# Two more items transposed by DMA instead of by the matrix engine, and a small DMA round trip moved into the sync engine's loop

## Chip, cores and metric

One NeuronCore of a Trainium2 chip runs the whole program. The metric is the device time of one execution in microseconds (us), as the median of three runs. Beside these runs one execution was profiled.

## The reference, cut to what matters

The input x has 2048 rows (tokens) of 512 float32 values. Two stages follow each other:

```python
# stage 1: a gated product, weights chosen by the token's expert (4 experts)
n = layernorm(x)
for e in range(4):
    g = silu(n @ ctx[e].T); u = n @ ctx[e].T          # the same matrix for both
    y = (g * u) @ ctx[e].T
    out = where(expert_of_token == e, y, out)
x = x + out
# stage 2: a product with a binarized weight
x = x + (layernorm(x) @ (sign(weight) * mean(abs(weight), axis=1)).T + bias)
```

The mean of a row's absolute weights is called alpha here (one value for each of the 512 outputs).

## The kernel before, in words

**Work.** The tokens are sorted by expert. Their rows lie in 16 tiles of 128 rows. A tile in which one expert ends and the next begins is worked once for each, so there are at most 19 **items** (a tile and an expert), numbered 0 to 18. Stage 1 goes by items, stage 2 by tiles.

**Stage 1 of item i.** VectorE (DVE) takes the statistics of the rows (`stats1`), GpSimd (POOL) makes the reciprocal root `rs1` (`constants1`), ScalarE (ACT) makes `h`, the rows less their mean (`norm1`, L402). The matrix engine (PE) needs `h` transposed, as a high part and a rest: `hT_hi` and `hT_lo`. There are two ways to it:

- Items below `FIRST_BY_DMA`: PE transposes `h` into a PSUM bank (`transpose1`, four instructions), ACT copies the high part out (`make_hT_hi`, L430), DVE subtracts it for the rest (`rest`, L645).
- Items from `FIRST_BY_DMA` on: ACT scales `h` by `rs1` to float16 (`make_part1_hi`, L421), DVE makes the rest in float16 (`make_part1_lo`, L665), the sync engine (SP) issues one DMA transpose of both 16-bit parts (`transpose_parts1`, L257), and ACT copies the result to `hT`, 128x1024 elements (L427). The buffers `parts1` and `parts1T` exist once each. So `transpose_parts1(j)` waits until `hT` of item j-1 has been copied out, and `norm1(j)` waits until DVE has read the `h` before it.

Then PE makes `product1` (12 matmuls into `ps_z`), ACT `make_silu` (L413), DVE `gate` (L688), PE transposes the gated rows (`transpose_g`), ACT and DVE split them (`make_gT_hi` L434, `rest`), PE makes `product2` (12 matmuls into `ps_y`), and DVE adds the rows (`residual`, L653). `product2(j)` waits for `residual(j-1)`, because there is one bank `ps_y`.

**Stage 2 of tile j** runs in the same loops, `LAG` = 5 items later: `stats2` (DVE, L658), `constants2` (POOL), `norm2` (ACT, L447), `make_part_hi` (ACT, L442), `make_part_lo` (DVE, L673), a DMA transpose (`transpose_parts2`, SP, L265), `product3_parts` (PE, L894, 8 matmuls), `scale_normed` (DVE, by `alpha2`), `finish` (POOL: an addition, then a scatter to DRAM). There are two `parts` and two `partsT`.

**Order.** Each engine has its program written out by hand and runs it in order. Numbers in brackets are item or tile:

```python
PE   body(i): product1(i); transpose1(i+1) if i+1 < FIRST_BY_DMA; product3_parts(i-6); product2(i-1); transpose_g(i)
ACT  body(i): make_silu(i); make_hT_hi(i+1); norm1(i+2); make_part1_hi(i+2) if i+2 >= FIRST_BY_DMA;
              make_gT_hi(i); norm2(i-4); make_part_hi(i-4); if i == 3: sum_weights(1); signs tail if i in (10, 12)
DVE  body(i): gate(i); rest hT(i+1) if i+1 < FIRST_BY_DMA; scale_normed(i-6); make_part1_lo(i+2) if i+2 >= FIRST_BY_DMA;
              signs if i in (3, 4); residual(i-1); stats2(i-4); rest gT(i); stats1(i+3); make_part_lo(i-4)
POOL body(i): constants1(i+2); finish(i-6); gathers; constants2(i-4); add_bias(i-4)
SP   loads; alpha write; alpha read; then for i from 5: transpose_parts2(i-5); transpose_parts1(i+2)
```

Parts whose tile or item does not exist yet are left out: stage 2 begins with body(4). "Signs" (L711) turns half of the weight into +-0.5 on DVE. `sum_weights` (L475) makes `row_abs`, the alphas, on ACT. They get to all 128 partitions by a round trip through DRAM: SP writes 512 single values (L245), waits, and reads them back as a broadcast to `alpha2` (L247).

Of the kernel before, what the change touches and what calls it, by code (L numbers as in the profile page):

```python
# [20 lines left out]
P = 128  # L21
LOG_P = 7
D = 512
KD = D // P
# [11 lines left out]
LAG = E + 1  # L36
LAST_ITEM, LAST_TILE = NI - 1, NT - 1
BY_DMA = NT - 1
UNIT = 2048.0
FIRST_BY_DMA = 7  # L40


def xattn_ffn(nc, x, token_ids, ctx_t, weight, weight_t, bias, out):
# [5 lines left out]
    with ctx:  # L49
        def sb(name, shape, dt=f32):  # L50
            return ctx.enter_context(nc.sbuf_tensor(name, shape, dt))

        def sem(name):
            return ctx.enter_context(nc.semaphore(name))
# [19 lines left out]
        alpha2 = sb("alpha2", [P, D])  # L74
        bias_bc = sb("bias_bc", [P, D])
        row_abs = sb("row_abs", [P, KD])
        alpha_dram = nc.dram_tensor("alpha_dram", (D,), f32).ap()
# [94 lines left out]
        s_row_abs, s_alpha_dram, s_alpha = sem("s_row_abs"), sem("s_alpha_dram"), sem("s_alpha")  # L172
# [34 lines left out]
        def z_scale(i):  # L207

            return (rs1_in if i < FIRST_BY_DMA else minus_in_unit)[:, i:i + 1]

# [6 lines left out]
        def has(j, n):  # L217

            return 0 <= j < n

        def at_least(eng, s, n):

            if n > 0:
                eng.wait_ge(s, n)
# [8 lines left out]
        @block.sync  # L233
        def _(sp):
            sp.dma_start(tid[:], token_ids.rearrange("(p c) -> p c", p=P)).then_inc(s_tid, 16)
            for w in range(E):
                if w in (2, 3):
                    sp.wait_ge(s_rows[w - 2], 16)
                sp.dma_start(raw[:, w], ctx_t[w].rearrange("(b p) d -> p b d", p=P)).then_inc(s_raw[w], 16)
            sp.dma_start(w_raw[:], weight.rearrange("(b p) d -> p b d", p=P)).then_inc(s_w_raw, 16)  # L240
            sp.dma_start(wt_raw[:], weight_t.rearrange("(b p) d -> p b d", p=P)).then_inc(s_wt_raw, 16)
            sp.dma_start(bias_bc[:], bias.partition_broadcast(P)).then_inc(s_bias, 16)
            sp.wait_ge(s_row_abs, KD)
            with nc.allow_non_contiguous_dma(reason="2 KB, once"):
                sp.dma_start(alpha_dram.rearrange("(b p) -> p b", p=P), row_abs[:]).then_inc(s_alpha_dram, 16)  # L245
            sp.wait_ge(s_alpha_dram, 16)
            sp.dma_start(alpha2[:], alpha_dram.partition_broadcast(P)).then_inc(s_alpha, 16)  # L247

            def transpose_parts1(j):

                n = j - FIRST_BY_DMA
                sp.wait_ge(s_part1_hi, n + 1)
                sp.wait_ge(s_part1_lo, n + 1)
                sp.wait_ge(s_hT_hi, j)
                if j == FIRST_BY_DMA:
                    sp.wait_ge(s_hT_lo, j)
                sp.dma_start_transpose(parts1T.bitcast(u16).rearrange("p (b t) -> p b t", t=P),  # L257
                                       parts1.bitcast(u16)).then_inc(s_parts1T, 16)

            def transpose_parts2(j):  # L260

                sp.wait_ge(s_part_hi, j + 1)
                sp.wait_ge(s_part_lo, j + 1)
                at_least(sp, s_m, j - 1)
                sp.dma_start_transpose(partsT[j % 2].bitcast(u16).rearrange("p (b t) -> p b t", t=P),  # L265
                                       parts[j % 2].bitcast(u16)).then_inc(s_partsT[j % 2], 16)

            for i in range(LAG, LAG + BY_DMA):
                if has(i - LAG, BY_DMA):
                    transpose_parts2(i - LAG)  # L270
                if has(i + 2, NI):
                    transpose_parts1(i + 2)
            for half in range(2):
                sp.wait_ge(s_scattered[half], 16 * (NT // 2))
# [3 lines left out]
        def _(pool):  # L278
# [28 lines left out]
            def power(j, mv, var, rs, s_stats, s_var, s_rs, unit=1.0):  # L307

                pool.wait_ge(s_stats, j + 1)
                g.tensor_scalar(var[:, j:j + 1], mv[:, j, 1:2], EPS, unit ** -2, ALU.add, ALU.mult)\  # L310
                 .then_inc(s_var, 1)
                pool.wait_ge(s_var, j + 1)
                g.tensor_tensor(rs[:, j:j + 1], var[:, j:j + 1], minus_half[:], ALU.pow).then_inc(s_rs, 1)  # L313

            def constants1(j):

                power(j, mv1, var1, rs1, s_stats1, s_var1, s_rs1, 1.0 if j < FIRST_BY_DMA else UNIT)
                if j >= FIRST_BY_DMA:
                    return
# [66 lines left out]
        def _(act):  # L386
# [8 lines left out]
            def norm1(j):  # L395
                tile = load(act, item_tile, j, NT - 1) if j > 0 else 0
                act.wait_ge(s_stats1, j + 1)
                if j <= FIRST_BY_DMA:
                    at_least(act, s_hT_ps, j)
# [583 lines left out]
```

## Time and profile before

| | |
|---|---|
| median of 3 runs | 173.9 us (173.34 to 174.0) |
| profiled execution | 173.28 us |
| its span in the trace | 171.4 us |
| PE busy | 159.4 us, 93% |
| DVE busy | 127.1 us, 74% |
| POOL busy | 107.0 us, 62% |
| ACT busy | 97.9 us, 57% |
| granted PE clock | full in 39 of 40 slices of the span |

The span is what the trace records; 1.9 us of the execution's time lie around it. PE means matmuls, PEld weight loads, SPq the queue of instructions of SP. "Issue to landing" is the time from the start of the instruction that issues a DMA until its semaphore is there.

### The profile page before, as it was taken

How to read it: one execution, taken by the hardware profiler on the slowest of the kernel's cores; microseconds unless marked ns; L12 is line 12 of the kernel's file. 1: busy time of each engine (PE TensorE's matmuls, PEld its weight loads, DVE VectorE, ACT ScalarE, POOL GpSimd, SP SyncE). 2: the span in 40 equal slices, each digit the busy share in tenths (PEclk: the TensorE clock that was granted, in tenths of full speed). 3: DMA queues.
4: the chain of work that ended last, by engine and by line, in shares of the span. 5: the costliest groups of instructions: out<-in, count | busy, mean ns of one | idle time of the engine just before them, and what ended most of it. 6: DMA issues, size and time to landing. Idle time of an engine off the chain costs nothing.

```text
span 171.4 us, 2860 instructions
## 1 busy us (share of the span) xinstructions
PE 159.4 (93%) x759; PEld 113.3 (66%) x759; DVE 127.1 (74%) x251; ACT 97.9 (57%) x151; POOL 107.0 (62%) x155
## 2 busy tenths in 40 slices
PE   4998999999998999999999999999999999989960
PEld 1435777878885677686868677666767676857450
DVE  3989889786889776867777777767685866848780
ACT  5454697746385656664655847594747475434300
POOL 5076668784074576767675757667676775546672
PEclk9999999999999999999999999999999999999995
DMA  3948999842007363535353535664544535322413
GB/s 103 385 127 288 351 399 389 265 144 67 4 2 173 72 128 61 122 61 122 61 122 69 123 74 126 82 128 72 130 75 112 101 86 122 61 77 50 124 63 122
DMA packets 35215, 22.48 MB, mean 131 GB/s; under 512 B 29824, under 2 KB 29824, under 8 KB 35200
## 3 DMA queue, kind: packets, MB, share of 16 engines
q1 hardware_dynamic: 32640, 13.91, 34.8%
q0 software_dynamic: 2560, 8.39, 15.1%
q8 instruction: 7, 0.11, 0.4%
q14 instruction: 8, 0.07, 0.2%
HBM read 11.02 MB, written 4.20 MB: 89 GB/s over the span
## 4 chain that ended last, share of the span: by engine, by line
DMA 31%; ACT 17%; PE 15%; DVE 13%; issue 11%; POOL 6%; SPq 2%; ACTq 2%; DVEq 1%; POOLq 1%
DMA raw<-raw 23%; ACT h L402 5%; DMA alpha_dram<-row_abs 5%; ACT raw L421 5%; DVE raw L665 5%; PE ps_z L827 4%; PE ps_y L827 3%; DMA xs<-in_x,token_of 2%; POOL out_rows_dram L349 2%; SPq L265 2%; ACT hT L427 2%; POOL rs L313 2%; DVE bn L658 2%; PE ps_y L834 2%; PE ps_z L834 2%
## 5 line engine op out<-in xcount | busy, mean ns | idle before, releaser
L344 POOL TENSOR_TENSOR out_rows<-xs,scaled 128x512 f32<-128x512 f32 x14 | 18.5, 1323 | 16.9 <-issue 14.3
L894 PE MATMUL ps_m<-raw 128*128 128x512 f16 x112 | 26.6, 380 | 0.8 <-DMA raw<-raw 0.8
L310 POOL TENSOR_SCALAR var<-mv 128x1 f32<-128x1 f32 x35 | 10.7, 307 | 25.2 <-DVE mv L660 20.1
L447 ACT ACTIVATE h<-xs,mv 128x512 f32<-128x512 f32 x16 | 11.6, 723 | 25.5 <-DVE mv L660 22.1
L827 PE MATMUL ps_y<-ct_hi,gT_hi 128*128 x72 | 22.3, 432 | 0.1
L313 POOL TENSOR_TENSOR rs<-var,minus_half 128x1 f32<-128x1 f32 x35 | 20.5, 586 | 2.9
L302 POOL DMA_INDIRECT xs<-in_x,token_of x16 | 16.5, 1029 | 9.3 <-DVE token_of L591 5.3
L827 PE MATMUL ps_z<-ct_hi,hT 128*128 x72 | 21.2, 415 | 0.3 <-ACT hT L430 0.3
L673 DVE SCALAR_TENSOR_TENSOR raw<-h,rs,raw 128x512 f16<-128x512 f32 x15 | 13.8, 918 | 8.8 <-ACT raw L442 8.8
L827 PE MATMUL ps_z<-ct_lo,hT 128*128 x72 | 19.9, 395 | 0.1
L834 PE MATMUL ps_y<-ct_hi,gT_lo 128*128 x72 | 19.9, 398 | 0.0
L834 PE MATMUL ps_z<-ct_hi,hT 128*128 x72 | 19.8, 396 | 0.0
L665 DVE SCALAR_TENSOR_TENSOR raw<-h,rs,raw 128x512 f16<-128x512 f32 x12 | 11.1, 924 | 11.7 <-ACT raw L421 11.7
L827 PE MATMUL ps_y<-ct_lo,gT_hi 128*128 x72 | 19.6, 394 | 0.0
L894 PEld LDWEIGHTS ps_m<-raw 128*128 128x128 f16 x112 | 9.9, 98 | 14.2 <-issue 4.3
L335 POOL TENSOR_TENSOR xs<-xs,bias_bc 128x512 f32<-128x512 f32 x15 | 19.1, 1275 | 0.0
L349 POOL DMA_INDIRECT out_rows_dram<-out_rows,token_of x14 | 15.9, 1136 | 4.0 <-POOL out_rows L344 4.0
L427 ACT ACTIVATE hT<-raw 128x1024 fp32r<-128x1024 f16 x12 | 12.7, 1057 | 6.5 <-DMA raw<-raw 6.5
L827 PEld LDWEIGHTS ps_y<-ct_hi,gT_hi 128*128 128x128 f32 x72 | 13.3, 190 | 4.2 <-issue 0.6
L434 ACT ACTIVATE gT_hi<-ps_gT 128x512 fp32r<-128x512 f32 x18 | 10.7, 593 | 9.2 <-PE ps_gT L813 9.2
L827 PEld LDWEIGHTS ps_z<-ct_lo,hT 128*128 128x128 f32 x72 | 13.5, 188 | 3.6 <-issue 0.4
L827 PEld LDWEIGHTS ps_y<-ct_lo,gT_hi 128*128 128x128 f32 x72 | 13.5, 188 | 3.2
(151 smaller groups left out, 293.2 us busy)
## 6 DMA issues: line engine op xcount, KB each, us to landing
raw<-in_ctx_t SPq DMA_DIRECT2D x4, 1024.0 KB, 7.6
w_raw<-in_weight SPq DMA_DIRECT2D x1, 1024.0 KB, 13.1
wt_raw<-in_weight_t SPq DMA_DIRECT2D x1, 1024.0 KB, 16.8
raw<-raw SPq DMA_TRANSPOSE x27, 3.2
xs<-in_x,token_of POOLq DMA_INDIRECT x16, 4.6
bias_bc<-in_bias SPq DMA_DIRECT2D x1, 256.0 KB, 17.7
alpha<-alpha_dram SPq DMA_DIRECT2D x1, 256.0 KB, 4.7
out_rows_dram<-out_rows,token_of POOLq DMA_INDIRECT x14, 4.7
```

The costliest lines, as they stand in the source:

```text
L302: pool.indirect_dma_start(out=xs[:, j * D:(j + 1) * D], out_offset=None, in_=x, in_offset=bass.IndirectOffsetOnAxis(ap=token_of[:, j:j + 1 ...
L313: g.tensor_tensor(rs[:, j:j + 1], var[:, j:j + 1], minus_half[:], ALU.pow).then_inc(s_rs, 1)
L335: g.tensor_tensor(tile_of(xs, j), tile_of(xs, j), bias_bc[:], ALU.add).then_inc(s_xb, 1)
L344: g.tensor_tensor(out_rows[half][:], tile_of(xs, j), scaled[:], ALU.add).then_inc(s_out, 1)
L349: pool.indirect_dma_start(out=out, out_offset=bass.IndirectOffsetOnAxis(ap=places, axis=0), in_=rows, in_offset=None).then_inc(s_scattered ...
L427: a.activation(hT[:], parts1T, ACT.Copy).then_inc(s_hT_hi, 1)
L447: a.activation(h2[:], tile_of(xs, j), ACT.Identity, bias=mv2[:, j, 0:1], scale=-1.0).then_inc(s_h2, 1)
L665: v.scalar_tensor_tensor(parts1[:, D:], h[:], rs1[:, j:j + 1], parts1[:, 0:D], ALU.mult, ALU.subtract).then_inc(s_part1_lo, 1)
L673: v.scalar_tensor_tensor(parts[j % 2][:, D:], h2[:], rs2[:, j:j + 1], parts[j % 2][:, 0:D], ALU.mult, ALU.subtract).then_inc(s_part_lo, 1)
L827: last = t.matmul(ps[:, cols], hi[:, k * P:(k + 1) * P], block, start=(start and k == 0), stop=(stop and k == KD - 1))
L834: last = t.matmul(ps[:, cols], lo[:, k * P:(k + 1) * P], block, start=False, stop=(stop and k == KD - 1))
L894: last = t.matmul(ps[:], block, half_sign16[:, k], start=(part == 0 and k == 0), stop=(part == 1 and k == KD - 1))
```

## The change

`FIRST_BY_DMA` goes from 7 to 5. Items 5 and 6 so leave the first way and take the second. For these two items PE's four transposes, ACT's copy from PSUM, DVE's rest and POOL's product `rs1_in` fall away; ACT's `make_part1_hi`, DVE's `make_part1_lo`, SP's DMA transpose and ACT's 128x1024 copy come in.

SP's loop begins two steps earlier, with i = 3 in place of 5. The alpha write stands ahead of step 4, the alpha read ahead of step 5. SP's order becomes: transpose_parts1(5), alpha write, transpose_parts1(6), alpha read, transpose_parts2(0), transpose_parts1(7), and from there as before.

```diff
-FIRST_BY_DMA = 7
+FIRST_BY_DMA = 5
...
-            sp.wait_ge(s_row_abs, KD)
-            with nc.allow_non_contiguous_dma(reason="2 KB, once"):
-                sp.dma_start(alpha_dram.rearrange("(b p) -> p b", p=P), row_abs[:]).then_inc(s_alpha_dram, 16)
-            sp.wait_ge(s_alpha_dram, 16)
-            sp.dma_start(alpha2[:], alpha_dram.partition_broadcast(P)).then_inc(s_alpha, 16)
+
+            def write_alpha():
+                sp.wait_ge(s_row_abs, KD)
+                with nc.allow_non_contiguous_dma(reason="2 KB, once"):
+                    sp.dma_start(alpha_dram.rearrange("(b p) -> p b", p=P), row_abs[:]).then_inc(s_alpha_dram, 16)
+
+            def read_alpha():
+                sp.wait_ge(s_alpha_dram, 16)
+                sp.dma_start(alpha2[:], alpha_dram.partition_broadcast(P)).then_inc(s_alpha, 16)
...
-            for i in range(LAG, LAG + BY_DMA):
+            for i in range(FIRST_BY_DMA - 2, LAG + BY_DMA):
+                if i == LAG - 1:
+                    write_alpha()
+                if i == LAG:
+                    read_alpha()
                 if has(i - LAG, BY_DMA):
                     transpose_parts2(i - LAG)
                 if has(i + 2, NI):
                     transpose_parts1(i + 2)
```

## Rows read from the trace of the kernel before

**Rows 1.** The chain that ended last: start us, us, what; first its sums.

```profile
by line: DMA raw<-raw 23.1%; issue 10.7%; ACT h L402 5.0%; DMA alpha_dram<-row_abs 4.9%; ACT raw L421 4.7%; DVE raw L665 4.7%; PE ps_z L827 3.5%; PE ps_y L827 3.4%; DMA xs<-in_x,token_of 2.2%; POOL out_rows_dram L349 1.9%; SPq L265 1.8%; AC
...
38.77 0.45 PE ps_gT L813 x4
...
41.24 8.44 DMA alpha_dram<-row_abs
...
53.43 3.10 DMA raw<-raw
...
56.55 0.29 ACT hT L427
...
65.16 0.28 ACT hT L427
```

**Rows 2.** The same chain, one turn of its loop, and one row of a later turn.

```profile
73.40 0.28 ACT hT L427
...
74.36 0.71 ACT h L402
...
75.18 0.73 ACT raw L421
...
75.94 0.88 DVE raw L665
...
76.87 4.55 DMA raw<-raw
...
81.44 0.28 ACT hT L427
...
97.29 0.57 ACT silu L413
```

**Rows 3.** Timeline of the same turn: start, us, engine, line, names, [idle before].

```profile
76.73 0.68 DVE L653 TENSOR_TENSOR xs<-ps_y,xs 128x512 f32 x1
...
79.99 0.67 ACT L413 ACTIVATE silu<-ps_z,minus_in_unit 128x512 f32<-128x512 f32 x1
...
81.57 0.75 DVE L688 SCALAR_TENSOR_TENSOR gu<-ps_z,minus_in_unit,silu 128x512 f32<-128x512 f32 x1 [0.49 <-issue]
```

**Rows 4.** Timeline, first matmuls of product1 of items 7, 8 and 17.

```profile
60.60 1.18 PE L827 MATMUL ps_z<-ct_hi,hT 128*128 x4
...
68.36 1.17 PE L827 MATMUL ps_z<-ct_hi,hT 128*128 x4
...
139.52 1.20 PE L827 MATMUL ps_z<-ct_hi,hT 128*128 x4
```

**Rows 5.** Timeline of body(3), into which the new work of item 5 comes.

```profile
38.43 0.80 POOL L313 TENSOR_TENSOR rs<-var,minus_half 128x1 f32<-128x1 f32 x1
...
38.78 0.75 DVE L711 TENSOR_SCALAR raw<-wt_raw 128x512 f16<-128x512 f32 x2
...
39.45 0.69 DVE L653 TENSOR_TENSOR xs<-ps_y,xs 128x512 f32 x1
...
42.20 1.18 PE L827 MATMUL ps_y<-ct_hi,gT_hi 128*128 x4
...
45.42 1.17 PE L827 MATMUL ps_z<-ct_hi,hT 128*128 x4
```

**Rows 6.** SP's issues in order of time; then landing times of L265.

```profile
49.69 0.34 SPq L247 DMA_DIRECT2D alpha<-alpha_dram  x1
50.15 3.10 SPq L265 DMA_TRANSPOSE raw<-raw  x1
53.43 1.23 SPq L257 DMA_TRANSPOSE raw<-raw  x1
...
DMA to landing us min/median/max: 3.0/3.1/5.4
```

**Rows 7.** Timeline around the scatter.

```profile
76.54 1.17 POOL L349 DMA_INDIRECT out_rows_dram<-out_rows,token_of  x1 [0.29 <-POOL out_rows L344]
```

**Rows 8.** Windows: range, busy us of PE, PEld, DVE, ACT, POOL, clock, DMA share, GB/s.

```profile
45.00:47.00 2.00, 2.00 (x12) 1.67 (x11) 1.45 (x3) 0.60 (x1) 0.00 (x0) 1.00 0.00 0
```

## The prediction

> **What bounds the kernel now.** The page shows PE busy 93% of the span, which invites the thought that work taken off PE is time gained. So the chain that ended last is the next view [rows 1]. Its largest sum is not PE but a DMA from `raw` to `raw`, the transposes: 23.1% of the span, with ACT's L402 and L421 and DVE's L665 behind it. From the alpha write at 41.24 us on the chain has no PE row at all. It goes through that write, the first DMA transpose on SP, the transpose of item 7 (3.10 us to landing), and reaches ACT's copy of hT(7) at 56.55 us. I call the start of that copy T7, and so on for other items.
>
> From T7 on the chain is a loop with one buffer [rows 2]: copy at 73.40, `h` at 74.36 (+0.96), `part1_hi` at 75.18 (+0.82), `part1_lo` at 75.94 (+0.76), DMA at 76.87 (+0.93), next copy at 81.44 (+4.57). One turn is 8.04 us, and the other turns at this stage are like it. A second path joins the same two copies: `residual` 0.79 us after `part1_lo`, then statistics, POOL's root and `part_hi`, then silu at 79.99, 6.59 us after the copy [rows 3]. The next copy can follow silu after 0.57 us, as in the turn at 97 us where ACT was the later path [rows 2]. This path takes 7.16 us, 0.9 less than the DMA path.
>
> PE takes 7.76 us per item in that stage (60.60 to 68.36, [rows 4]). At item 7 it is late on its own account: hT(7) is complete at 57.6, `product1(7)` starts at 60.60 [rows 4]. Those 3.0 us of cushion shrink by some 0.28 us per item, and nothing waits for PE. The end is set by T7 plus a fixed sequence. **So the question is what the change does to T7.**
>
> **Item 5, first step.** PE saves its transposes of items 5 and 6, some 0.45 us each, like the four of `transpose_g` in the chain [rows 1]. POOL's root for item 5 is ready at 39.23 (38.43 + 0.80, [rows 5]), behind the last gathers. `part1_hi(5)` on ACT then starts at 39.31 and `part1_lo(5)` on DVE at 40.07, by the distances of [rows 2]. SP issues at 41.0. DVE was free at 38.8, so it stands for 1.3 us and works 0.9. Behind this wait are the signs (0.67), then `residual(2)`, which now ends at about 42.3 instead of 40.1. `product2(3)` waits for it: it starts at 42.3, where before it began at 42.20 behind the transposes that now fall away [rows 5]. PE's saving for item 5 is thus used up. ACT's `make_gT_hi(3)` and `sum_weights(1)` move by 0.8 us; both are covered, since `product2(3)` starts after 42 us and the alphas are not wanted before SP's issue is over.
>
> **The first DMA transpose of the program.** It has a row: 3.10 us on SP against 1.23 us for the next, and 5.4 us to landing against a median of 3.1 [rows 6]. It stood right behind the alpha read, so either being first or the broadcast ahead of it made it long. The bounds are 3.1 and 5.4. I take 5.4, because SP itself was busy for 1.9 us more, and the broadcast ahead of it took SP only 0.34. T5 = 41.0 + 5.4 = 46.4; with the lower bound it is 44.1. Before, `product1(5)` started at 45.4 [rows 5]; now it can start at about 47.5.
>
> **T5 to T6.** Nothing of the cushion is left: `product1(5)`, the transpose of item 6 and all behind them follow T5. Two paths again. DMA: 0.96 + 0.82 + 0.76 + 0.93 + 3.1 = 6.57 us (no scatter yet, so the landing is that of item 7, 3.10, [rows 1]). ACT and DVE: stage 2 begins in body(4), so the 7.16 us path holds, with the second half of the signs (0.67, [rows 5]) ahead of `residual(3)`: 7.83 us. The later one counts: T6 = 54.2.
>
> **T6 to T7.** 7.16 us by ACT and DVE. By DMA 6.57 with a landing of 3.1, 8.04 with 4.57. `finish(0)` with its scatter comes only after `product3(0)`, later than this transpose, so I take 7.16: T7 = 61.4 (at most 62.2).
>
> **The moved alpha trip.** Before, SP waited 8.1 us for the write to land, but the alpha read, `transpose_parts2(0)` and the transpose of item 7 followed within 3.8 us of its landing [rows 6], close to when their parts were ready; what it cost item 7 is about a microsecond. Now the write is issued behind the first transpose, at 44.1, and lands by 52.5 by its 8.44 us [rows 1]. The transpose of item 6, issued at 49.9, needs no alpha. The read and `transpose_parts2(0)` stand behind it; the latter's parts are ready only at about 54.9. So the alpha trip is hidden under DVE's and ACT's path to T6. If it were not covered, its price is the second rival's.
>
> **Sum.** T7 moves from 56.55 to 61.4: +4.85 us. From T7 to T8 the turn took 8.61 us before (65.16 less 56.55, [rows 1]; the first scatter ran beside the transpose); I leave it so, though it might be 8.05. All later turns, the tail too, hang on the loop: nothing is given back, because PE moves less than the loop does. In the profiled execution 173.28 + 4.85 = 178.1 us. The median of the runs is 0.6 above that execution, so 173.9 + 4.85 = 178.8 us. A change under 0.5% (0.9 us) could not be told from none. Likeliest case's own range: 177.7 (T7 to T8 in 8.05) to 179.7 (T7 at 62.2).
>
> **Rivals.**
> 1. *The first transpose is not slow.* The 3.10 us came from the broadcast ahead of it. Then T5 is 44.1 and all moves by 2.3 less: +2.55, 176.4 us. For it: the alpha read was issued 0.46 us ahead [rows 6]. Against: SP's busy time, as above.
> 2. *The alpha write holds back the transpose of item 6.* The trace shows no DMA traffic at 45 to 47 us [rows 8], yet the write lands only at 49.68. If it starts when the transpose of item 5 has landed (46.4), it lands at 54.85; if the transpose of item 6 then still needs its 1.9 us (3.10 less 1.23 of issue), T6 is 56.7 instead of 54.2: +7.35, 181.2 us. It decides when the write lands after about 53 us. The Trainium skill (DMA: Bandwidth & Descriptors, section "Queues, rings and completion order") says that a transfer's semaphore increment lands only after every earlier write of that DMA engine; by this rule alone, without the 1.9 us, T6 would be 54.9, and the sum +5.5. No row of this trace has a transpose beside an open alpha write.
> 3. *Not slower.* The 4.57 us landing occurs where a scatter was issued 0.33 us before the transpose (76.54 against 76.87, [rows 2, 7]); without one it was 3.10. If the shifted stage parts the two, the loop falls to the 7.16 us path and PE with 7.76 sets the pace. PE: `residual(3)` ends at 51.1, `product2(4)` at 53.9, `gate(5)` at 56.0 (silu 53.6, +1.58, +0.75), `transpose_g(5)` 56.4, `product1(6)` 59.2, `product3(0)` 61.1, `product2(5)` 63.9: `product1(7)` at 64.3 instead of 60.60. Ten items of 7.76 us later it is 141.9 instead of 139.52 [rows 4]: +2.4, 176.3 us. Together with rival 1 (2.3 less) it is +0.1, 174.0 us: no slower than today. It decides when landings fall below 4.3 us. Against it: the scatter hangs on `scale_normed`, which hangs on `gate`, hence on the same loop, so both keep their distance. To be faster the loop would also have to reach item 7 earlier than today, for which I see only the 0.9 us that PE saves.
>
> **Chances.** Likeliest case 0.55, rival 1 0.20, rival 2 0.12, rival 3 0.09 (half of it within 0.5%), anything else 0.04. Faster 0.03, same 0.06, slower 0.91. The range takes in rival 1 and rival 2 with 0.9 and 0.8 us around them: 175.5 to 182.0.
>
> **What the profile after would show.** The first DMA transpose at about 41.0 with 3.10 us on SP and a landing near 46.4; the copies of hT(5), (6), (7) near 46.4, 54.2, 61.4; `residual(2)` ending near 42.3; PE idle ahead of `product1(5)` (about 2 us) and around `product2(4)`; turns of 8.04 us from T8 on. The forecast is wrong if T7 is not later than 56.55, if PE rows stand in the chain after 60 us, or if the turns get shorter.

## The result

| | before | after |
|---|---|---|
| median | 173.89 us (173.34 to 174.0, 4 runs) | 175.82 us (175.38 to 176.07, 4 runs) |
| ratio after / before | | 1.0115, 95% interval 1.0085 to 1.0145 |
| profiled execution, its span | 173.28, 171.4 us | 176.07, 174.0 us |

The change made the kernel slower by 1.9 us (1.5 to 2.5). The forecast was 4.9. The direction and the place were right and the size was not. Here and below, ratios leave out runs more than 1.5% above the fastest run of the same kernel.

### The profile page after: what moved, and what is told of

The parts are those of the page before. It is cut to its first block, busy times and chain, and to the rows that moved or that the text cites. A ratio compares the mean times of both kernels' runs of the same rounds, so it can differ in the third digit from the quotient of the medians.

```text
span 174.0 us, 2850 instructions
## 1 busy us (share of the span) xinstructions
PE 159.8 (92%) x751; PEld 112.6 (65%) x751; DVE 127.7 (73%) x251; ACT 99.9 (57%) x153; POOL 106.2 (61%) x153
## 4 chain that ended last, share of the span: by engine, by line
DMA 26%; ACT 18%; DVE 16%; POOL 14%; issue 14%; PE 6%; ACTq 2%; DVEq 1%; POOLq 1%; SPq 0%
DMA raw<-raw 25%; ACT raw L429 6%; DVE raw L673 6%; POOL xs L310 6%; ACT h L410 5%; PE ps_warm L805 4%; POOL rs L321 3%; DVE bn L666 2%; DVE xs L661 2%; ACT hT L435 2%; POOL out_rows_dram L357 2%; POOL out_rows L352 1%; ACT raw L450 1%; ACT half_sign L476 1%; POOL var L318 1%
## 5 line engine op out<-in xcount | busy, mean ns | idle before, releaser
L673 DVE SCALAR_TENSOR_TENSOR raw<-h,rs,raw 128x512 f16<-128x512 f32 x14 | 13.0, 926 | 14.8 <-ACT raw L429 14.8
L681 DVE SCALAR_TENSOR_TENSOR raw<-h,rs,raw 128x512 f16<-128x512 f32 x15 | 13.7, 917 | 8.7 <-ACT raw L450 8.4
L435 ACT ACTIVATE hT<-raw 128x1024 fp32r<-128x1024 f16 x14 | 14.8, 1057 | 7.3 <-DMA raw<-raw 7.3
L842 PEld LDWEIGHTS ps_z<-ct_hi,hT 128*128 128x128 f32 x72 | 13.4, 188 | 3.2
```

Of the source, the lines that this page charges most:

```text
L435: a.activation(hT[:], parts1T, ACT.Copy).then_inc(s_hT_hi, 1)
L673: v.scalar_tensor_tensor(parts1[:, D:], h[:], rs1[:, j:j + 1], parts1[:, 0:D], ALU.mult, ALU.subtract).then_inc(s_part1_lo, 1)
L681: v.scalar_tensor_tensor(parts[j % 2][:, D:], h2[:], rs2[:, j:j + 1], parts[j % 2][:, 0:D], ALU.mult, ALU.subtract).then_inc(s_part_lo, 1)
L842: last = t.matmul(ps[:, cols], lo[:, k * P:(k + 1) * P], block, start=False, stop=(stop and k == KD - 1))
```

## The profile after

Three stretches of each kernel show where the time went. The first row of each fence is the stretch up to `product1(7)`, the second the stage in which every item comes by DMA, the third the tail. Columns: range, then busy us of PE, PEld, DVE, ACT and POOL with their instructions, granted clock, DMA share, GB/s. First the kernel before:

```profile
38.00:60.60 22.60, 21.79 (x108) 17.00 (x107) 18.00 (x32) 13.18 (x22) 10.24 (x19) 1.00 0.30 68
60.60:139.50 78.90, 78.46 (x363) 55.80 (x361) 59.16 (x99) 50.16 (x73) 53.77 (x70) 1.00 0.49 98
139.50:171.40 31.90, 24.89 (x133) 18.01 (x132) 19.39 (x34) 10.65 (x16) 18.48 (x21) 0.94 0.35 90
```

The same three of the changed kernel:

```profile
38.00:63.20 25.20, 21.71 (x100) 15.96 (x99) 18.66 (x32) 15.32 (x24) 9.28 (x17) 1.00 0.50 83
63.20:142.10 78.90, 78.47 (x363) 55.85 (x361) 59.20 (x100) 50.12 (x73) 54.04 (x70) 1.00 0.49 98
142.10:174.00 31.90, 24.91 (x133) 18.04 (x132) 19.36 (x34) 10.67 (x16) 18.46 (x21) 0.98 0.35 90
```

The second stretch was cut to the same length in both, and it holds the same work: `product1(17)` starts at 142.14 us instead of 139.52, and `product1(7)` at 63.22 instead of 60.60, both 2.62 us later. The tails are as long as each other too. All 2.6 us lie in the first stretch, between 38 and 63 us: PE stands still for 3.5 us of it (25.20 less 21.71) where it stood still for 0.8, with eight matmul instructions fewer.

The chain that ended last goes through that stretch like this (start us, us, what); it answers to [rows 1]:

```profile
38.54 0.58 POOL rs L321
39.15 0.73 ACT raw L429
39.90 0.77 DVE raw L673
40.73 3.20 DMA raw<-raw
43.95 0.28 ACT hT L435
...
47.31 4.58 DMA raw<-raw
...
52.13 0.28 ACT hT L435
...
55.35 0.69 DVE xs L661
...
58.54 0.67 ACT silu L421
59.21 0.19 ACT hT L435
...
63.35 4.33 DMA raw<-raw
```

The copies of hT(5), hT(6) and hT(7) start at 43.95, 52.13 and 59.11 us (the last overlaps with silu). In the kernel before, T7 was 56.55 [rows 1]. So T7 moved by 2.56 us, `product1(7)` from 60.60 [rows 4] to 63.22, and the span by 2.6. SP's issues, which answer to [rows 6]:

```profile
40.73 1.35 SPq L261 DMA_TRANSPOSE raw<-raw  x1
42.13 0.57 SPq L247 DMA_DIRECT2D alpha_dram<-row_abs  x1
47.31 3.27 SPq L261 DMA_TRANSPOSE raw<-raw  x1
51.95 0.34 SPq L251 DMA_DIRECT2D alpha<-alpha_dram  x1
52.40 3.25 SPq L269 DMA_TRANSPOSE raw<-raw  x1
55.77 1.26 SPq L261 DMA_TRANSPOSE raw<-raw  x1
```

The first transpose of the program takes 1.35 us here and lands after 3.20. The second and the third take over 3 us each. In the timeline PE's standing time has names (a group that stood has the idle time and its releaser in brackets). The kernel before has one such group in its first stretch:

```profile
55.72 1.89 PE L894 MATMUL ps_m<-raw 128*128 128x512 f16 x8 [0.81 <-DMA raw<-raw]
```

The changed kernel has three:

```profile
45.38 0.66 PE L821 MATMUL ps_gT<-ident,gu 128*128 128x128 f32 x4 [0.27 <-DVE gu L696]
...
53.33 0.66 PE L821 MATMUL ps_gT<-ident,gu 128*128 128x128 f32 x4 [1.65 <-DVE gu L696]
...
58.35 1.89 PE L902 MATMUL ps_m<-raw 128*128 128x512 f16 x8 [1.57 <-DMA raw<-raw]
```

PE does not wait for the copy of hT(5): `product1(5)` follows `transpose_g(4)` at once. PE waits for `gate(5)` (1.65 us), then for the first transpose of stage 2 (1.57 us).

## Experiments

Names beginning with b7 are edits of the kernel before, those with a5 edits of the changed one; a6 stands between. Each was timed against runs of the kernel before on its own chip. Their medians were 173.82 us for the two alpha_act kernels, a6 and the probe; 174.06 for the no_write and the alpha_pe kernels; 173.28 for a5_pe_rs_early, b7_pe_load, b7_dbl and a5_dbl; and 174.15 for the rest. Ratios, not medians, compare across the groups. T7 is that of one profiled execution.

| run | ratio to before | T7, us | edit |
|---|---|---|---|
| b7_alpha_act | 0.9966 (0.9947 to 0.9986) | 56.40 | alpha's DMAs on ACT's queue |
| a5_alpha_act | 1.0083 (1.0055 to 1.011) | 58.56 | the same |
| a6 | 1.008 (1.0057 to 1.0104) | 57.93 | item 6 by DMA, item 5 not |
| b7_no_write | 0.9971 (0.9952 to 0.999) | 55.76 | no alpha write |
| a5_no_write | 1.0079 (1.0052 to 1.0105) | 58.42 | no alpha write |
| b7_alpha_pe | 1.0013 (0.9998 to 1.0027) | 56.34 | alpha on chip |
| a5_alpha_pe | 1.0102 (1.0077 to 1.0128) | 58.52 | alpha on chip |
| a5_pe_rs_early | 1.0138 (1.0106 to 1.017) | 58.22 | and root of item 5 earlier |
| b7_pe_load | 1.0101 (1.0078 to 1.0125) | 56.28 | 8 matmuls more |
| b7_dbl | 0.987 (0.9838 to 0.9902) | 57.57 | two buffers |
| a5_dbl | 0.9971 (0.9946 to 0.9997) | 61.14 | two buffers |
| a5_order | 1.021 (1.0185 to 1.0235) | 58.84 | residual ahead of part1_lo |
| a5_order_dbl | 0.9886 (0.9863 to 0.991) | 59.12 | both |
| b7_dbl_pe_load | 0.9933 (0.9908 to 0.9958) | 57.65 | b7_dbl, 8 matmuls more |
| b7_pe_load_late | 0.999 (0.9978 to 1.0003) | 57.38 | 4 matmuls more |

In the kernels with two buffers T7 is later by design (the copy stands behind the next item's parts) and does not compare with the others. The T7 of b7_pe_load_late lies ahead of its edit: in that execution the alpha write took 9.3 us (41.35 to 50.64) instead of 8.4, so T7 can move by about a microsecond from one execution to another. The probe ran once and took 178.34 us.

### What made the first transpose slow

**b7_alpha_act, a5_alpha_act.** Both take the alpha DMAs out of SP and add on ACT:

```diff
                     make_part1_hi(i + 2)
+                if i == 5:
+                    act.wait_ge(s_alpha_dram, 16)
+                    act.dma_start(alpha2[:], alpha_dram.partition_broadcast(P)).then_inc(s_alpha, 16)
...
                 if i == 3:
                     sum_weights(1)
+                    with nc.allow_non_contiguous_dma(reason="2 KB, once"):
+                        act.dma_start(alpha_dram.rearrange("(b p) -> p b", p=P), row_abs[:]).then_inc(s_alpha_dram, 16)
```

> The kernel before, but ScalarE issues the alpha write (after its sums, body 3) and the alpha read (body 5), on its own queue, so that SP's queue holds no plain DMA near its first transpose. Theory (a transpose's issue is slow, 3.1 to 3.3 us, when a plain DMA went ahead of it on SP's queue): the first transpose takes 1.23 us on SP, the copy T7 comes at 55.9 instead of 56.55 (then set by silu), and the time falls by 0.65 us. Rival (the first transpose of a program is slow): it takes 3.1 us again, T7 at 56.2, -0.35 us. Rival (PE sets the end): no change in time although T7 is earlier.

> The changed kernel (items from 5 on by DMA) with the alpha write and read issued by ScalarE on its own queue. Theory: the transpose of item 6, 3.27 us on SP in the changed kernel, takes 1.23 and lands after 3.1 instead of 4.6 us; T6 moves from 52.1 to 51.6 and is then set by silu, T7 from 59.1 to 58.6, time -0.5 us against the changed kernel, +1.5 to +2 against the one before. Rival (the alpha trip inside the loop is the whole loss): the time falls back to that of the kernel before, -2 us.

In b7_alpha_act the first transpose still took 2.83 us on SP, so the plain DMA ahead of it on the same queue was not the reason. In the profiled execution T7 came 0.15 us earlier; the time fell by 0.6 us (0.2 to 0.9), more than that. In a5_alpha_act T6 and T7 came at 51.59 and 58.56 as foreseen, 0.55 us earlier than in the changed kernel, although the transpose of item 6 still took 2.89 us on SP and not the 1.23 expected; 1.4 us of loss stayed. The alpha trip's place in SP's loop is not the whole loss.

**probe.** Four plain DMAs, each ahead of a stage 2 transpose: a small load (i = 7), a small load that is waited for (9), a write of 512 single values to DRAM (13) and a broadcast read of 256 KB (15).

```diff
+                if i in (7, 9, 13, 15):
+                    at_least(sp, s_part_lo, i - LAG + 1)
+                if i == 7:
+                    sp.wait_ge(s_prep_lo, E * KD)
+                    sp.dma_start(raw[:, 2, 0, 0:NC].bitcast(i32), token_ids.rearrange("(p c) -> p c", p=P)).then_inc(s_pr[0], 16)
+                if i == 9:
+                    sp.dma_start(raw[:, 2, 1, 0:NC].bitcast(i32), token_ids.rearrange("(p c) -> p c", p=P)).then_inc(s_pr[1], 16)
+                    sp.wait_ge(s_pr[1], 16)
+                if i == 13:
+                    with nc.allow_non_contiguous_dma(reason="2 KB, once"):
+                        sp.dma_start(probe_dram.rearrange("(b p) -> p b", p=P), row_abs[:]).then_inc(s_pr[2], 16)
+                if i == 15:
+                    sp.dma_start(raw[:, 2, 2], bias.partition_broadcast(P)).then_inc(s_pr[3], 16)
                 if has(i - LAG, BY_DMA):
                     transpose_parts2(i - LAG)
```

> The kernel before with four plain DMAs more on SP's queue, each right ahead of a transpose of stage 2: a small load (8 KB), a small load whose landing is waited for first, a write of 512 single values, a broadcast read of 256 KB. Theory (a plain DMA ahead makes the issue of the next transpose slow): 3.1 to 3.3 us on SP for each of the four, 1.23 for all others. Rival (only a plain DMA still in flight does it): 1.23 for the second. Rival (only the first transpose of a program is slow): 1.23 for all four.

All four transposes took 1.24 us on SP: my theory as written fell. But the write did something else. SP's timeline around it:

```profile
113.81 0.38 SPq L281 DMA_DIRECT2D probe_dram<-row_abs  x1
114.29 1.24 SPq L267 DMA_TRANSPOSE raw<-raw  x1
117.81 4.32 SPq L259 DMA_TRANSPOSE raw<-raw  x1
122.24 1.25 SPq L267 DMA_TRANSPOSE raw<-raw  x1
```

and the chain of the same kernel:

```profile
114.29 8.50 DMA raw<-raw
122.79 0.05 issue
122.84 0.39 PE ps_m L911
```

The transpose right behind the write was issued at once, but landed only 8.50 us later, at 122.79, where the median is 3.1 [rows 6]. The write itself was issued at 113.81 and took 8.8 us, to 122.6. The next transpose needed 4.32 us on SP and landed after 8.0, and a scatter of POOL's queue issued in between, at 117.49, landed after 8.1 us instead of 4.7. So the transpose right behind the write landed together with it, what was issued 4 us behind it took 3.4 us longer than usual to land, on another queue too, and a transpose issued 4 us after the write was slow to issue. The small loads did nothing of the kind. Behind the broadcast read the transpose took 3.81 us to land, 0.8 more than usual. The Trainium skill (DMA: Bandwidth & Descriptors, section "Queues, rings and completion order") states that a semaphore increment lands only after every earlier write of its DMA engine, across queues. The trace agrees: the transpose landed at 122.79, 0.2 us after the write at 122.6.

**b7_no_write, a5_no_write.** The write is left out, and the read takes the bias in place of the alphas, so these two kernels scale stage 2 by the bias. In b7 a wait keeps the read where it was. For b7:

```diff
-            sp.wait_ge(s_row_abs, KD)
-            with nc.allow_non_contiguous_dma(reason="2 KB, once"):
-                sp.dma_start(alpha_dram.rearrange("(b p) -> p b", p=P), row_abs[:]).then_inc(s_alpha_dram, 16)
-            sp.wait_ge(s_alpha_dram, 16)
-            sp.dma_start(alpha2[:], alpha_dram.partition_broadcast(P)).then_inc(s_alpha, 16)
+            sp.wait_ge(s_part_lo, 1)
+            sp.dma_start(alpha2[:], bias.partition_broadcast(P)).then_inc(s_alpha, 16)
```

> The kernel before without the write of alpha to DRAM; the read of 256 KB stays right ahead of the first transpose, but reads the bias, so stage 2 is scaled by the bias and not by alpha. Theory (the write of 512 single values is what slows the transposes behind it): the first transpose takes 1.23 us on SP, T7 about 55.9 instead of 56.55, time -0.6 us. Rival (the first transpose behind a broadcast read, or the first of its code, is slow): 2.8 to 3.3 us again, T7 within 0.3 of before.

> The changed kernel without the write of alpha; the read at its place in SP's loop reads the bias (stage 2 is scaled by the bias). Theory (the write holds the landing of the transpose of item 6 until its own, 51.9 us): the transpose of item 6 takes 1.23 us on SP and lands after 3.1 us, near 50.4; T6 51.6 (set by silu) instead of 52.1, T7 58.6 instead of 59.1, time 0.5 us under the changed kernel, so still 1.4 to 2 us over the one before: the rest is the DMA loop that starts late. Rival (the alpha trip is the whole loss): the time of the kernel before or less.

SP's timeline of b7_no_write answers to [rows 6]:

```profile
49.76 0.34 SPq L244 DMA_DIRECT2D alpha<-in_bias  x1
50.22 1.30 SPq L262 DMA_TRANSPOSE raw<-raw  x1
52.14 1.23 SPq L254 DMA_TRANSPOSE raw<-raw  x1
```

The same transpose at the same time, with a broadcast read of the same size ahead of it, takes 1.30 us on SP instead of 3.10. The long issue came neither from its being the first of the program nor from the broadcast, but from the write. Its landing fell from 5.4 to 3.9 us. The 0.8 us above the usual 3.1 are the broadcast's: in b7_alpha_pe below, with neither write nor read, the landing is 3.14. T7 came at 55.76, and the time fell by 0.5 us. In a5_no_write T6 was 51.45 and T7 58.42, and 1.4 us (0.9 to 1.8) of loss stayed.

The write holds the transpose of item 6, so that T6 came at 52.13 in the changed kernel and at 51.45 here. But it costs the kernel before about as much. Between the two kernels without the write the ratio is 1.0079 / 0.9971 = 1.011, the same as between the two with it. The other pairs of the table, both kernels edited alike, give 1.012 (alpha on ACT), 1.009 (alpha on chip) and 1.010 (two buffers), each known to 0.3 or 0.4%. So none of the change's 1.9 us can be put down to the write. Without it, the copies of hT(5), (6) and (7) come 1.15, 2.31 and 2.66 us later than in b7_no_write (at 42.64, 49.14 and 55.76 there): the loss arises at the start of item 5 and on the way from T5 to T6.

One thing was open together with every transpose issue of over 2 us: a fetch of the program's own code (the profile calls it instruction), one transfer of 8 or 16 KB on queue q8 or q14. Its share of the 16 DMA engines from 48.5 to 53 us, in the kernel before and then in b7_no_write:

```profile
q14 instruction: 1, 0.01, 4.6%
q14 instruction: 1, 0.01, 0.7%
```

That is 3.3 us (49.10 to 52.38) against 0.5. Whether SP waits for this fetch or both wait for something else, no run tells.

### How much of the loss is the number of items

**a6.** `FIRST_BY_DMA = 6` in the changed kernel, nothing else.

> The changed kernel with FIRST_BY_DMA = 6: item 5 by the matrix engine again, item 6 by DMA, alpha write ahead of the transpose of item 6, read behind it. Theory (each item taken into the DMA loop early replaces a step of 6.46 us by one of 7 to 8): T6 about 50.2, T7 about 57.4 against 56.55 before and 59.1 changed: +0.9 us against before. Rival (the loss is a fixed price of the alpha trip's new place): the same +1.9 us as the whole change.

T6 was 50.74 and T7 57.93, 1.38 us later than before; the time rose by 1.4 us (1.0 to 1.8), more than the 0.9 expected. T7 stands between the kernel before (56.55) and the changed one (59.11), so it grows with each item taken in early. The time cannot tell a6 (1.0057 to 1.0104) from the whole change (1.0085 to 1.0145).

### Alpha without a DMA, and an earlier start

**b7_alpha_pe, a5_alpha_pe.** No alpha DMAs; one line each on POOL (body 4), PE and ACT (body 5):

```diff
+                    g.tensor_tensor(diag[:], ident[:].unsqueeze(1).broadcast_to([P, KD, P]),
+                                    row_abs[:].unsqueeze(2).broadcast_to([P, KD, P]), ALU.mult).then_inc(s_diag, 1)
...
+                    t.matmul(ps_half[:], ones[:], diag[:].rearrange("p a b -> p (a b)"), start=True, stop=True)\
+                     .then_inc(s_alpha_ps, 1)
...
+                    a.activation(alpha2[:], ps_half[:], ACT.Copy).then_inc(s_alpha, 1)
```

> The kernel before with alpha spread to all partitions on the chip and no DMA for it: GpSimd multiplies the identity by the four columns of alphas, one float32 matmul with ones sums over partitions, ScalarE copies the bank to alpha2 in a gap. Theory (T7 plus a fixed sequence is the end): the first transpose is issued near 49.9 and the transpose of item 7 near 52.3 instead of 53.4; T7 55.9, time -0.6 us. The matmul adds about 0.9 us to the matrix engine ahead of item 6, where it then waits for the first transpose of stage 2 anyway. Rival (the matrix engine sets the end): +0.9 us or no change.

> The changed kernel with the same on-chip alpha. Theory: as without the write, T6 51.6, T7 58.6, -0.5 us against the changed kernel, about +1.5 against before. Rival (the alpha trip is the whole loss): at or under the time of the kernel before.

The first transpose took 1.30 us. T7 came at 56.34, only 0.2 earlier, because the matmul (two rows of together 1.02 us in the trace) made PE's `product1(6)` later and silu with it. No gain in b7. a5_alpha_pe reached the T6 and T7 foreseen (51.55, 58.52) and lost 1.8 us against before.

**a5_pe_rs_early.** `constants1(5)` ahead of POOL's last two gathers, on a5_alpha_pe.

```diff
-                if has(i + 2, NI):
+                if has(i + 2, NI) and i != 3:
                     constants1(i + 2)
+                if i == 2:
+                    constants1(5)
```

> The changed kernel with on-chip alpha, and GpSimd's root for item 5 ahead of its last two gathers instead of behind them, which lets the first 16-bit part of item 5 start near 37.6 instead of 39.1 us. DVE is then the later one, free for it at 39.0 instead of 39.9. Theory (the end follows the start of the loop): T5 43.0 instead of 43.9, T6 50.7, T7 57.6, time 0.9 us under the same kernel with the old order (175.86), so about +0.9 against before. Rival (the matrix engine sets the end): its product1(5) and the rest move little, under 0.3 us gained.

A miss of size. SP issued 1.3 us earlier, at 39.41, but the landing took 4.17 us instead of the 3.15 of a5_alpha_pe. Two gathers issued at 37.26 and 38.59 on POOL's queue were still open then; that they held it is likely and not shown. T5 gained 0.3 us, T7 0.3, the time nothing that can be told (1.0138 against 1.0102, intervals overlapping).

### Which engine sets the end

**b7_pe_load, b7_pe_load_late.** One matmul into an unread bank in PE's bodies 8 to 15, or 12 to 15.

```diff
+                if 8 <= i < 16:
+                    t.matmul(ps_half[:], warm_src[:, 0:P], warm_src[:], start=True, stop=True)
                 transpose_g(i)
```

> The kernel before with one matmul of 128x512 float16 more in each of the bodies 8 to 15 of the matrix engine, into a bank that nobody reads: 8 x 0.22 = 1.8 us of work. Theory (the loop through ScalarE, VectorE and the DMA sets the end, the matrix engine has up to 3.0 us of cushion that shrinks by 0.28 us per item): no more than 0.5 us slower. Rival (the matrix engine, 93% busy, sets the end): +1.8 us.

> The kernel before with one matmul more only in the matrix engine's bodies 12 to 15, 0.9 us of work. The eight of b7_pe_load cost 1.6 us, but its trace has them nowhere in the chain; one landing of 6.3 instead of 4.5 us is there. Theory A (that landing, in the turn after body 9, was chance or phase): 0 to 0.3 us slower here. Theory B (matrix engine and loop are both at the limit by item 12, so that work on either counts in full): +0.9 us.

The eight cost 1.75 us (1.4 to 2.2), as the rival said. Yet the chain has no PE row in that stage, only this:

```profile
76.59 4.53 DMA raw<-raw
...
84.65 6.34 DMA raw<-raw
```

One turn took 9.87 us instead of 8.05, and the others were as before. In it the scatter issued 0.3 us ahead took 6.4 us to land instead of 4.7, and four of its packets ran 5 to 6 us after its issue, where the other turns have none so late. A code fetch of 16 KB began at 88.1 us, while that scatter was open (its row from 87 to 89 us):

```profile
q8 instruction: 1, 0.02, 4.0%
```

The 6.0 us landing in b7_alpha_pe's turn at 60 us, the one in b7_no_write, and both long turns of a5_order have such a fetch inside the scatter too. But a fetch inside a scatter is not enough: in the kernel before, the scatter issued at 60.07 has one of 8 KB at 62.3 and one of 16 KB at 64.2 us and lands after 4.75 us as usual, with the fetches at nearly the same places as in b7_alpha_pe. The four matmuls of b7_pe_load_late changed the time by nothing (0.999) and left all turns as before (7.97 to 8.26 us). So 0.9 us of work on PE in bodies 12 to 15 costs nothing, as the prediction's cushion says. In b7_pe_load the whole loss of the profiled execution is the one long turn: `product1(18)` starts 1.6 us later, and the chain has no PE row in that stage. That a fetch made that landing long is inferred from five coincidences, with the exception named; no run moved a fetch alone, and why the eight matmuls brought it about stays open.

**b7_dbl, a5_dbl.** On the alpha_act kernels: two `parts1`, two `parts1T`, two semaphores, and on ACT from body 6 on another order:

```diff
-                sp.wait_ge(s_hT_hi, j)
+                sp.wait_ge(s_hT_hi, j - 1)
...
-                if has(i + 1, NI):
+                if i < 6:
                     make_hT_hi(i + 1)
                 if has(i + 2, NI):
                     norm1(i + 2)
                 if FIRST_BY_DMA <= i + 2 < NI:
                     make_part1_hi(i + 2)
+                if i >= 6:
+                    make_hT_hi(i + 1)
```

> The kernel before with alpha's DMAs on ScalarE's queue and two buffers for the 16-bit parts and their transposes, and from body 6 on ScalarE makes the parts of item i+2 ahead of the copy of item i+1, so that a landing no longer lies on the loop. Theory (landing of 4.5 us beside a scatter makes the turn 8.05 us where ScalarE and VectorE need 7.2 and the matrix engine 7.76): turns fall to 7.76, then set by the matrix engine, from product1(7) at 60.6; product1(18) at 146.0 instead of 147.3, time -1.3 us or a little more against before. Rival (the matrix engine already sets the pace): no more than the 0.5 us of alpha's new queue.

> The same two buffers and orders on the changed kernel (items from 5 on by DMA, alpha's DMAs on ScalarE's queue). Theory: product1(7) stays near 62.2, from there 7.76 us per item: product1(18) at 147.6, as late as before the change or 0.3 later; time within 0.5 us of the kernel before, 1.3 us or more under the same kernel with one buffer (175.49). Rival (the loss of the change does not hang on the loop): 175.5 again.

b7_dbl is 1.3% faster than the kernel before, 2.3 us (1.7 to 2.8), the fastest of all; b7_alpha_act, with one buffer, has 0.3% of it. Its chain is PE from 36 to 151 us (shares of the window from 36 us on):

```profile
by line: PE ps_y L832 21.2%; PE ps_z L832 20.2%; PE ps_m L899 15.1%; PE ps_y L839 10.8%; PE ps_z L839 10.1%; PE ps_gT L818 4.7%; issue 1.8%; PE ps_y L899 1.4%; PE ps_hT L818 1.1%; POOLq L49 0.9%; POOL out_rows_dram L345 0.7%; DVE xs L769 0.
```

The transposes of stage 1 are now issued mostly ahead of the scatter, and their median landing is 3.1 us, against 4.5 with one buffer. That is direct evidence for the loop: take the landing off it, and the next copies come at PE's 7.76 us (65.46, 73.22, 80.98, 88.74) instead of 8.04 and more. In the profiled execution `product1(18)` starts 2.07 us earlier than in the kernel before (145.24 against 147.31); 1.10 of it come from the items between, and 0.97 from `product1(7)`, which starts at 59.63 instead of 60.60 for a reason ahead of the new order (the first transpose of stage 2 landed 1.0 us earlier). a5_dbl gained as much over a5_alpha_act, and is still 1.0% slower than b7_dbl (0.9971 against 0.987). So the change costs some 1.8 us also where PE sets the pace. PE stands still for 1.62 us ahead of `transpose_g(5)`, waiting for `gate(5)`, and `product1(7)` starts at 62.42 against 59.63.

**b7_dbl_pe_load.** The eight matmuls on b7_dbl.

> The kernel before with two buffers (b7_dbl) and one matmul more in the matrix engine's bodies 8 to 15, 1.8 us of work. Theory (in this kernel the matrix engine alone sets the end): +1.7 to +1.8 us against b7_dbl, 172.5. Rival (loop still near): less.

It cost 0.0063 of ratio, 1.1 us (0.4 to 1.8), on 1.8 us of work. `product1(18)` starts 2.65 us later than in b7_dbl, of which 0.97 lie ahead of the new matmuls (`product1(7)` at 60.60 against 59.63); the other 1.68 are nearly the work added. PE is the pace there.

### Where the loss arises

**a5_order, a5_order_dbl.** In DVE's bodies 3 to 5 `residual` and `stats2` stand ahead of `part1_lo` and the signs; on a5_alpha_pe, without and with two buffers.

```diff
-                if FIRST_BY_DMA <= i + 2 < NI:
+                if FIRST_BY_DMA <= i + 2 < NI and i > 5:
+                    make_part1_lo(i + 2)
+                residual(i - 1, prev_tile)
+                if has(i - LAG + 1, NT):
+                    stats2(i - LAG + 1)
+                if FIRST_BY_DMA <= i + 2 < NI and i <= 5:
                     make_part1_lo(i + 2)
                 if i in SIGNS:
...
-                residual(i - 1, prev_tile)
-                if has(i - LAG + 1, NT):
-                    stats2(i - LAG + 1)
```

> The changed kernel with on-chip alpha, and on VectorE, in bodies 3 to 5 only, residual and stats2 ahead of part1_lo and the signs. Theory (the loss arises because VectorE waits in body 4 for the parts of item 6, so for hT(5), and residual(3), stats2(0), norm2(0), silu(5) and gate(5) queue behind it, and the matrix engine behind gate(5)): transpose_g(5) at 51.6 instead of 53.3, T6 50.7 instead of 51.6, T7 57.2 instead of 58.5, time 1.3 us under the same kernel in the old order, so +0.5 against before. Rival (the loss is the wait for the landing of item 5's transpose itself): no change, +1.6 to +2.1 against before.

> The same with the two buffers for parts and transposes: candidate for a fast version. Theory: the matrix engine sets the pace from product1(7) at about 60.0, 7.76 us per item; 1.9 us under a5_dbl (172.99), so about 171.1, within 0.5 us of b7_dbl (170.75). Rival (the loss is the wait for item 5's landing): as a5_dbl.

silu(5) moved from 51.0 to 49.54 and `transpose_g(5)` from 53.3 to 52.48, so PE's wait for `gate(5)` was the queue on DVE:

```profile
52.48 0.66 PE L829 MATMUL ps_gT<-ident,gu 128*128 128x128 f32 x4 [0.17 <-DVE gu L702]
```

It fell from 0.78 us in a5_alpha_pe (where the alpha matmul fills 1 us of the gap) to 0.17, and `product1(7)` came at 60.65 instead of 61.45, as early as in the kernel before. But `part1_lo(6)` is now behind `stats2(0)`: its transpose lands 1.3 us later than in a5_alpha_pe (51.60 against 50.30), T6 stays at 51.62 and T7 at 58.84. And two later turns took 9.6 and 9.7 us (each with a fetch inside the scatter again), so a5_order as a whole is the slowest of the table, 2.1%. With two buffers the order counts: 0.9886 against 0.9971 of a5_dbl, 1.5 us less, and `product1(7)` at 60.30 against 62.42. The two also differ in how alpha travels, on chip here and by ACT's queue in a5_dbl; with one buffer that alone moved `product1(7)` from 62.19 (a5_alpha_act) to 61.45 (a5_alpha_pe), so not all of the 2.12 us is the order. The time is within the interval of b7_dbl. DVE's order, alpha on chip and a second buffer together take the loss of the change back; a gain over b7_dbl did not show.

## Why the prediction was wrong in size

| step | predicted | measured |
|---|---|---|
| part1_hi(5), part1_lo(5), issue on SP | 39.31, 40.07, 41.0 | 39.15, 39.90, 40.73 |
| residual(2) ends, product2(3) starts | 42.3, 42.3 | 41.9, 42.08 |
| first transpose: on SP, landing | 3.10, 5.4 | 1.35, 3.20 |
| T5 | 46.4 | 43.95 |
| T5 to T6 | 7.83 | 8.18 |
| T6 to T7 | 7.16 | 6.98 |
| T7 | 61.4 | 59.11 |
| T7 to T8 | 8.61 | 8.59 |
| product1(7) | 64.3 | 63.22 |
| time | 178.8 | 175.82 |

**The step that failed** is "The first DMA transpose of the program": the term of 5.4 us to landing, which measured 3.20. It carries 2.2 us of the error of 3.0. The row that I priced it by was a transpose issued 0.5 us after the landing of a write of 512 single values, and b7_no_write shows that this write made it slow. By the differences between runs (5.4 before, 3.9 in b7_no_write, 3.14 in b7_alpha_pe), 1.5 of the 5.4 us hang on the write and 0.8 on the broadcast read. In the changed kernel the first transpose stands ahead of both. I had put both bounds (3.1 and 5.4) and chose the wrong one. Rival 1, with the lower bound, gave T5 44.1, +2.55 us and 176.4 us, and T7 moved by 2.56. Its size was right. Its reason, that the read made the 3.10 us on SP, was not: behind a read SP needs 1.30 us (b7_no_write) and 1.24 (probe). That the sum meets T7 to the hundredth is luck: T5 came 0.15 us before its 44.1, the step to T6 was 0.35 longer than forecast and the step to T7 0.18 shorter.

**The rest of the error**, 0.6 us, lies between the profiled executions and the medians: T7 moved by 2.56 us in the profiled pair, whose times differ by 2.8, and the medians differ by 1.9. Executions of one kernel differ by half a microsecond (173.34 to 174.0), and adding a shift from one execution to a median keeps that error.

**The bound and the loop** were right. T7 plus a fixed sequence gave the end: `product1(7)` and `product1(17)` both moved by 2.62 us. b7_dbl confirms from the other side that the landing was on the loop. b7_pe_load speaks against it by its time (1.75 us for 1.8 us of work); its trace, with the loss in one long landing, and b7_pe_load_late, with none, speak for it.

**T5 to T6** was nearly right, but by another path than I wrote. ACT and DVE needed 7.66 us (T5 43.79 to T6 51.45 in a5_no_write; I had 7.83). The 8.18 were set by the transpose of item 6, with 3.27 us on SP and landing after 4.58. This is rival 2's mechanism, which I had declared covered: the write was issued at 42.13, not 44.1, and SP's read behind it, which waits for that write's landing, could go only at 51.95. The transpose of item 6 landed at 51.89. The hold was there and cost half a microsecond, since the write had begun before. The prediction read [rows 8] as a stretch without DMA traffic. That view counts a transfer where it starts; a code fetch of 16 KB ran from 43.21 to 46.61 us.

**"Nothing is given back, because PE moves less than the loop does"** was right in its first half. PE moved as far as the loop, 2.62 us against 2.56. I had computed 3.7 against 4.85. The two are coupled in bodies 4 to 6: PE waits for `gate(5)`, which stands on DVE behind the same parts that start the loop. The 2 us of idle time forecast ahead of `product1(5)` did not come, since T5 was early; PE stood ahead of `transpose_g(5)` and `product3(0)`.

**Rival 3** said that shifting scatter and transpose apart would bring the turn to PE's pace. In the changed kernel they keep their distance of 0.3 us (63.02 and 63.35), as the prediction argued. The mechanism itself is real: b7_dbl parts them and gets 7.76 us for the items that follow.

## What to carry to other kernels

- Before a single row becomes a term, look at what was open on the DMA queues when it was measured. The same instruction took 3.10 us behind a small scattered write and 1.30 without it.
- Work moved to DMA from a busy engine helps only if the landing is not on a loop with one buffer. Here PE was 93% busy and yet not the bound. A second buffer and an earlier issue, with alpha on another queue, gave 1.3%; two items more on the single-buffer path cost 1.1%.
- When an engine in order waits for a new transfer, cost what stands behind it: here residual, statistics and gate behind the parts of an item that was not due.

## What the runs showed of the hardware

- A write of 512 single float32 values from 128 partitions to DRAM took 8.4 us (kernel before), 8.8 (probe) and 9.3 (b7_pe_load_late) to land. A transpose issued 0.5 us behind it landed after 8.50 us instead of 3.1, and a scatter of another queue, issued 3.7 us behind it, after 8.1 instead of 4.7.
- In the kernel before no DMA packet started between 45 and 47 us [rows 8], while that write was open.
- Transposes took 2.1 to 4.3 us on SP instead of 1.23 when issued 4 to 10 us after such a write (a5_dbl 2.12, b7_alpha_act 2.83, a6 3.56, probe 4.32), also when the write went by ACT's queue. One issued 0.5 us behind it took 1.24 (probe). A code fetch that itself took 3.3 us instead of 0.5 was open with the 3.10 us issue of the kernel before. Why SP is slow then is open.
- A transpose right behind a broadcast read of 256 KB landed after 3.9 us (b7_no_write) and 3.8 (probe) instead of 3.1.
- A transpose issued 0.3 us behind a scatter lands with it: median 4.5 us against 3.1 when it mostly goes ahead (b7_dbl).
- A scatter with a code fetch of 16 KB starting 3.7 us after its issue landed after 6.4 us instead of 4.7 (b7_pe_load), two with one 2.4 us after it landed after 6.0 (a5_order); one with a fetch 4.2 us after it landed after 4.75 (kernel before). The turn of the loop was 1.8 us longer in b7_pe_load, nearly as much as the whole change. That the fetch is the cause is not shown.
